# Second experts' weighted results added to the output by the scattering transfers, without a combining stage

### What is the reference?

```
scores = softmax(flat @ gate_w) + gate_b
_, topi = top_k(scores, 2)                        # two experts of 16 for each of 2048 tokens
weights = take_along_axis(flat @ gate_w, topi)    # the weight is the raw logit
per expert: the 320 tokens of the largest weight among those that chose it
    y = (silu(xs @ w1) * (xs @ w3)) @ w2 * weight
out = zeros.at[idxs].add(ys)                      # scatter add over all experts
out = out + mean over two shared experts of swiglu(flat)
x = x + out
```

### Which lines change?

- The weight of a token's choice rides along in its row: rows of `top_in` get 259 numbers, which are 256 values, token number, weight, token number again. GpSimd copies the weights into the rows before the first and before the second 16 scatters.
- SP stores `x` (with the shared experts' mean) to the output at the beginning of the experts' block. VectorE makes this `x` between its first four multiplications there.
- VectorE multiplies each result tile by the slots' weights while it takes it out of PSUM.
- GpSimd scatters each tile straight into the output; the transfer adds to what stands there. Numbers above 2047 are skipped. Unused slots carry such numbers.
- Two transfers that add to one output row must not overlap. So GpSimd waits until one expert's scatters have landed before it issues the next expert's. The third tile holds rows of two experts, and one token can stand in both; it is scattered twice, first the odd expert's half, then, after that has landed, the even one's, each time with the other half's numbers out of bounds.
- SP's loads of the next experts' rows now wait for both scatters of the third tile.
- `combine_top2`, `top_out` and its zeros are gone. The iota beside the first attention writes two columns instead of one.

```diff
+            eng.wait_ge(s_ix, 1)
+            eng.tensor_copy(z[:, :, ROW], w_k[:, 0, :]).then_inc(s_id2, 1)
             for n in range(NT):
                 dispatch(eng, 0, n)
             eng.wait_ge(s_s, 16 * NT)
-            eng.iota(z[:, :, D:ROW].bitcast(I32), pattern=[[P, NT], [0, 1]], base=N, channel_multiplier=1).then_inc(s_id2, 1)
-            eng.wait_ge(s_id2, 2)
+            eng.tensor_copy(z[:, :, ROW], w_k[:, 1, :]).then_inc(s_id2, 1)
+            eng.wait_ge(s_id2, 5)
...
                 def _(eng):
+                    for b in range(B):
+                        eng.wait_ge(s_res, b + 1)
+                        eng.dma_start(self.out[b].rearrange("(t p) d -> p t d", p=P), x[:, b * ST:(b + 1) * ST, :]).then_inc(s_out, 16)
                     for i in range(4, E1):
                         eng.wait_ge(s_y, 5 * ((i - 4) // 2 + 1))
                         self.load_expert_weights(eng, i)
                         eng.wait_ge(s_st[i % 2], 32 * (i // 2 - 1))
-                        eng.wait_ge(s_st3, 16 * (i // 2 - 1))
+                        eng.wait_ge(s_st3, 32 * (i // 2 - 1))
                         self.load_expert_rows(eng, XS, i)
...
                     def scatter(ids, rows, sem):
-                        eng.indirect_dma_start(out=YS, out_offset=bass.IndirectOffsetOnAxis(ap=ids.bitcast(U32), axis=0),
-                                               in_=rows, in_offset=None).then_inc(sem, 16)
+                        eng.indirect_dma_start(out=out, out_offset=bass.IndirectOffsetOnAxis(ap=ids.bitcast(U32), axis=0),
+                                               in_=rows, in_offset=None, bounds_check=N - 1, oob_is_err=False,
+                                               compute_op=ALU.add).then_inc(sem, 16)
+
+                    def scatter_third(i, part):
+                        scatter(third_id[:, i // 2 % 2, 2 * part:2 * part + 1], y3[:, i // 2 % 2, :], s_st3)
+
+                    eng.wait_ge(s_out, 16 * B)
                     for i in range(E1):
...
+                        pair = i // 2
+                        if i % 2 == 0:
+                            need(eng, s_st3, 32 * pair)
+                        else:
+                            eng.wait_ge(s_st[0], 32 * (pair + 1))
+                        for j in range(2):
+                            eng.wait_ge(s_yb, first_tile(i) + j + 1)
+                            scatter(xs[:, i % 4, j, D:ROW], ys[:, i % 2, j, :], s_st[i % 2])
+                        if i % 2 == 1:
+                            eng.wait_ge(s_yb, first_tile(i) + 3)
+                            scatter_third(i, 1)
+                            eng.wait_ge(s_st[1], 32 * (pair + 1))
+                            eng.wait_ge(s_st3, 32 * pair + 16)
+                            scatter_third(i, 0)
+                    eng.wait_ge(s_st3, 32 * (E1 // 2))
...
-                                to = ys[:, a % 2, j, :] if j < 2 else y3[:, a // 2 % 2, :]
-                                eng.tensor_copy(to, py[:, n % 2, 0:D]).then_inc(s_yb, 1)
+                                if j < 2:
+                                    to, weight = ys[:, a % 2, j, :], xs[:, a % 4, j, ROW:ROW + 1]
+                                else:
+                                    to, weight = y3[:, a // 2 % 2, :], third_id[:, a // 2 % 2, 1:2]
+                                eng.tensor_scalar(to, py[:, n % 2, 0:D], weight, None, ALU.mult).then_inc(s_yb, 1)
```

More of the change, by code:

```diff
@@ L516, in attention_turned @@
             if rows is not None:
[L517 to L519 removed]
+                blank = self.sb("blank", [P, 2, BLANK, ROW2], ctx=ctx)
+                s_id = self.sem("s_id", ctx)
                 s_bl = [self.sem("s_bl", ctx) for _ in range(2)]
@@ L1579, in route_and_share @@
                 counts, s_ix = self.top2_capacity(block, ctx, pt, lgG, asG, oh, scatter)
-                shared = self.shared(block, ctx, z, zT, common_out, scatter, s_ix, XS, YS)
+                shared = self.shared(block, ctx, z, zT, common_out, scatter, s_ix, XS, w_k)
                 @block.tensor
@@ L1863, in top2_capacity, with shared @@
         return parts, s_ix
-    def shared(self, block, ctx, z, zT, out, scatter, s_ix, XS, YS):
+    def shared(self, block, ctx, z, zT, out, scatter, s_ix, XS, w_k):
         t = self.t
@@ L2029, in experts @@
             s_st = [self.sem("s_st", ctx) for _ in range(2)]
-            s_st3 = self.sem("s_st3", ctx)
+            s_st3, s_res, s_out = (self.sem(n, ctx) for n in ("s_st3", "s_res", "s_out"))
+            out = self.out.rearrange("b s d -> (b s) d")
             LOADS = (3 + len(CAP_TILES) + 1) * 16
@@ L2158, in _ @@
                                 gated(i, m)
[L2159 to L2181, removed]
-                    eng.wait_ge(s_o, 16 * B)
-                @block.vector
-                def _(eng):
-                    do = Chain(eng, s_ch)
-                    for b in range(B):
-                        eng.wait_ge(s_g[b], 16 * TOPK)
-                        for k in range(TOPK):
-                            for n in range(b * ST, (b + 1) * ST):
-                                do(eng.scalar_tensor_tensor(out=x[:, n, :], in0=y[:, n, k, :], scalar=w_k[:, k, n:n + 1], in1=x[:, n, :],
-                                                            op0=ALU.mult, op1=ALU.add))
-                            do.wait()
-                        eng.sem_inc(s_b, 1)
+                                if i == 0:
+                                    add_common(m)
 def build(nc, t, out):
@@ L2228, in fetch @@
                 p.load_weights(eng, f["Wq"], f["Wk"], f["Wv"], f["bq"], f["bk"], f["bv"])
-            p.attention_turned(QS, KS, Z, fetch, landed, s_qk=s_qk, rows=(XS2, YS2))
+            p.attention_turned(QS, KS, Z, fetch, landed, s_qk=s_qk, rows=XS2)
             p.output(Z, False, p.x, p.x, Z, fetch=lambda eng: eng.wait_ge(p.s_w, 16 * 6))
@@ L2300, in build @@
             p.place_experts(ctx)
-            p.route_and_share(p.x, p.Z, zT, w_k, oh, scatter, XS2, YS2, common)
-            p.experts(XS2, YS2, common, p.x)
-            p.combine_top2(w_k, YS2, p.x)
+            p.route_and_share(p.x, p.Z, zT, w_k, oh, scatter, XS2, common)
+            p.experts(XS2, common, p.x)
         early.close()
```

58 lines of the change are left out of this document (28 added, 30 removed).

### What does the profiler show before the change?

One profiled execution on the slowest core, in us unless ns is written; L12 is line 12 of the kernel. 1 busy time (PEld: TensorE's weight loads), 2 busy tenths in 40 slices (PEclk: granted clock), 3 DMA queues, 4 the chain that ended last, 5 costly groups with the idle time before them and its releaser, 6 DMA issues. The chain is left out here.

```text
span 1715.4 us, 24392 instructions
## 1 busy us (share of the span) xinstructions
PE 1534.5 (89%) x8304; PEld 1020.2 (59%) x8304; DVE 1081.6 (63%) x2688; ACT 839.4 (49%) x1341; POOL 492.8 (29%) x325
## 2 busy tenths in 40 slices
PE   7899999989999996699956899899979999999992
PEld 4566666565644444489944555555634657777771
DVE  5699999754878758446566888888755440222223
ACT  3688888634566671322217787778522221111110
POOL 0112110004000000301116999999323234111110
PEclk9999999989999998899978999999979999999996
DMA  7444522015443314557746978898160012245434
GB/s 251 166 154 148 163 88 62 26 45 189 106 117 104 97 39 154 203 201 253 255 185 218 320 272 313 267 321 294 40 221 1 0 38 93 85 134 180 134 111 163
DMA packets 139208, 266.20 MB, mean 155 GB/s; under 512 B 25296, under 2 KB 69840, under 8 KB 129744
## 3 DMA queue, kind: packets, MB, share of 16 engines
q1 hardware_dynamic: 132896, 249.55, 44.1%
q0 software_dynamic: 5136, 14.06, 2.3%
q10 hardware_dynamic: 1056, 1.05, 0.2%
HBM read 206.98 MB, written 57.60 MB: 154 GB/s over the span
## 5 line engine op out<-in xcount | busy, mean ns | idle before, releaser
L669 DVE CUSTOM_DVE_ANT_0 X<-pS,M 128x512 f32<-128x512 f32 x512 | 340.7, 689 | 61.0 <-POOL M L596 38.9
L619 PE MATMUL pT<-ident,X 128*128 128x128 f32 x2048 | 305.6, 273 | 2.8 <-ACT PT L707 2.8
L610 PE MATMUL pS<-k,q 65*128 65x512 f32 (+1 forms) x512 | 254.6, 497 | 47.0 <-DVE mx L669 33.1
L596 POOL TENSOR_TENSOR M<-C,M 128x2048 f32<-128x2048 f32 x63 | 286.2, 4582 | 7.0 <-DMA M<-in_fside_Bx16xSxS 6.5
L619 PEld LDWEIGHTS pT<-ident,X 128*128 128x128 f32 x2048 | 254.0, 140 | 42.5 <-ACT X L697 3.8
L466 PE MATMUL pO<-PT,V 128*17 128x512 f32 x1536 | 200.6, 598 | 1.0 <-ACT OT L900 1.0
L610 PEld LDWEIGHTS pS<-k,q 65*128 65x128 f32 (+1 forms) x512 | 98.3, 192 | 165.5 <-DVE mx L669 101.2
L870 DVE TENSOR_REDUCE nm<-pS 128x1 fp32r<-128x512 f32 x256 | 163.7, 686 | 38.9 <-PE pS L810 29.6
L697 ACT ACTIVATE X<-X,nm 128x512 f32<-128x512 f32 x256 | 164.0, 712 | 24.9 <-POOL nm L579 24.7
L697 ACT ACTIVATE X<-X,mx 128x512 f32<-128x512 f32 x256 | 165.2, 716 | 3.4 <-DVE mx L669 3.1
L681 DVE COPY PT<-pT 128x1024 f32<-128x1024 f32 x128 | 156.1, 1220 | 6.7 <-PE pT L619 6.7
(11 more groups left out here) (317 smaller groups left out, 2145.9 us busy)
## 6 DMA issues: line engine op xcount, KB each, us to landing
M<-in_fside_Bx16xSxS SPq DMA_DIRECT2D x64, 1024.0 KB, 7.3
w<-in_L_ffn_ew SPq DMA_DIRECT2D x48, 512.0 KB, 5.3
w<-in_L_ffn_W SPq DMA_DIRECT2D x23, 1024.0 KB, 5.4
q<-q_stacks SPq DMA_DIRECT2D x192, 64.0 KB, 3.6
k<-k_stacks SPq DMA_DIRECT2D x128, 64.0 KB, 3.0
xs<-top_in SPq DMA_DIRECT2D x51, 128.5 KB, 2.3
k_stacks<-hi SPq DMA_DIRECT2D x24, 256.0 KB, 2.4
q_stacks<-hi SPq DMA_DIRECT2D x24, 256.0 KB, 2.0
```

The source lines that it names most:

```text
L596: eng.tensor_tensor(M[:, slot], C[:, b % 2], M[:, slot], ALU.subtract).then_inc(s_m, 1)
L610: eng.matmul(pS[:, qt % 2, :], of, by, start=True, stop=True).then_inc(s_s, 1)
L619: ins = eng.transpose(pT[:, kt, qt * P:(qt + 1) * P], X[:, t % 3, qt, kt * P:(kt + 1) * P], self.ident[:])
L669: eng.tensor_tensor_reduce(X[:, i % 3, qt, :], pS[:, qt % 2, :], M[:, slot, qt, :], 2.0 if not per_group else 1.0, HIGHEST if not per_grou ...
```

### What were the times without the change?

| | |
|---|---|
| time, median of 3 runs | 1716.94 us (1716.25 to 1717.53) |
| time of the profiled execution | 1717.3 us |
| its span in the profile | 1715.4 us |
| TensorE busy | 1534.5 us (89%) |
| VectorE busy | 1081.6 us (63%) |
| ScalarE busy | 839.4 us (49%) |
| GpSimd busy | 492.8 us (29%) |
| granted TensorE clock, mean of the span | 0.957 |

### What was predicted before the run?

TensorE bounds the experts' stage; the last 23.2 us hold none of its work. Net gain -20.5, dispatch +0.5 and adding +1.0 make -19.0: from 1716.94 to 1697.9 us, range 1694 to 1706.

### What happened to the run time?

Change in run time: -0.99%.

The changed kernel takes 1700.89 us (median of 4 runs, 1699.28 to 1701.71) where the kernel before took 1716.6 beside it: ratio 0.9901, 95% interval 0.9888 to 0.9913. That is faster, by 16 us: the interval leaves out 1. It is 3.0 above the 1697.9 that was predicted, inside the range.

What follows compares the result with a forecast made beforehand.

Steps and rivals of the forecast that it cites:

- The combining stage: Program's end, load of results, VectorE's additions and stores, without TensorE work: all 23.2 us were to go.
- x: Extra landing time of the third tile's two adding scatters together: taken as +1.0 us, between -1.0 and +3.8.
- well beyond 0.96 us: Sign that the prediction is wrong: GpSimd's scatter instructions growing well beyond their 0.96 us.
- The rule of the Trainium skill: Summing in the transfer runs at about half rate: x +1.4 or +2.9, time 1698.3 or 1699.8.
- The release: At the end, from a release to a GpSimd scatter: 0.28 us, read from the third tile's scatter before.
- The block's end: From the last scatter's landing through the block's barrier: 3.8 us, unchanged; span to end 6 to 8 after first scatter's landing.
- Dispatch: Slots ready to TensorE's start on the experts: weight copies ahead of the scatters add +0.5 us, ends 0 and +0.7.
- The experts' stage: SP's longer wait for the third tile's scatters does not reach TensorE: no stall while x stays below 4.3.
- The four additions and the four stores: Head of the experts' stage: additions of 1.22 us each and 512 KB stores fit into idle time, cost 0.
- Case 1: Rival: dear scatters, +4.0 us each, make SP's six waits reach TensorE; 1727.1 us, slower; chance 0.08.
- Case 3: Rival: scatters with mostly skipped numbers land at once, x = -1.0, first copy hidden; 1695.4 us; chance 0.12.
- case 4: Rival: skipped numbers still cost a written row each, x up to 3.8; 1700.7 us; chance 0.73 together with the forecast.

Runs made afterwards that it cites:

- e_plain: The changed kernel with scatters that still skip out-of-bounds numbers but write instead of add: 1698.27 us, ratio 0.9871 to the kernel before.
- e_add_all: The changed kernel with adding scatters without bounds checks, all 128 rows into a separate array: 1701.20 us, ratio 0.9891 to the kernel before.
- e_plain_all: The changed kernel with scatters that neither add nor check bounds, all rows written to a separate array: 1697.34 us, ratio 0.9869 to the kernel before.
- e_delay9: The changed kernel with nine GpSimd memsets between the third tile's two halves, in all pairs but the last: 1754.16 us, ratio 1.0204 to the kernel before.
- e_four_ids: The changed kernel with four slots instead of two for the third tile's numbers, so SP's row loads skip that wait: 1702.30 us, ratio 0.9907.

### Why was the prediction right, and where it was off?

- **The combining stage (-23.2).** Right. All of it went, and what took its place is the second scatter with its wait, and a longer block end.
- **x.** Taken +1.0, bounded by -1.0 and +3.8; measured 1.58 (2.70 + 3.68 against 2 x 2.4). The even half cost +1.28, the empty one +0.3, not 0. The bounds from one small load held; inside them the addition's 0.6 us on GpSimd was missing from the reasoning, and the reason for a small value, that at most half of the 128 rows move, did not hold: the extra is 1.39 us with 64 rows and 1.26 with 128. The prediction named "well beyond 0.96 us" as a sign that it is wrong; that sign came, 1.56. In the stage it cost nothing, since GpSimd has time there; at the end it is part of the first release below.
- **The rule of the Trainium skill**, "Collectives: The Full Stack", section "The bandwidth ceiling: the fold count and why AG ≠ RS ≠ AR": its estimate was a doubling of the time behind the instruction. The Trainium skill states the two reads and the half rate there for ReduceScatter in a ring of cores at large sizes; that it holds for one small transfer was the prediction's own step. The runs show 1.30 to 2.12 us for the even half (e_plain to the change) and 1.42 to 2.09 for a full tile, a factor of 1.5 to 1.6. By it the time was to be 1698.3 with the even half alone; its x of 1.4 is near the even half's 1.28, but half of that 1.28 lies in the instruction, of which the rule does not speak.
- **The release (0.28, twice).** This is the step that failed most: 1.03 and 0.83 us. The 0.28 was read from a scatter that itself carries the wait and finds GpSimd free. Ahead of the first, both are gone: the MOVE carries the wait, and GpSimd is busy with the scatter before until 1687.01. Either alone makes most of it: 0.80 with the MOVE and GpSimd free (e_plain), 0.91 with GpSimd busy and no MOVE (e_add_all), 0.28 with neither (e_plain_all). Ahead of the second, the wait for the landing is an instruction of its own, and 0.73 to 0.85 pass in all four kernels.
- **The block's end (3.8, "comes from one row").** 4.37, by the drain's 83 ns for each of eight more scatters, 0.66, less 0.1 in the short steps around the drain. With the second release and the even half's landing this puts the span's end 8.9 us behind the odd half's landing; the sign that the prediction named was 6 to 8.
- **Dispatch (+0.5).** The size is right by luck, the cause another. The first copy hid: from the slots to the first scatter, copy included, it is 0.79 us (1396.67 to 1397.46) against 1.04 (1397.12 to 1398.16 in the earlier trace rows). The second takes 0.49 where the iota took 0.18:

```profile
1396.97 0.21 POOL L1966 COPY Z<-w_k 128x16 f32<-128x16 f32 x1 [16.49 <-DVEq L1859]
...
1397.46 1.05 POOL L1951 DMA_INDIRECT top_in<-Z,scatter  x1 [0.28 <-POOL Z L1966]
```

```profile
1419.86 0.49 POOL L1970 COPY Z<-w_k 128x16 f32<-128x16 f32 x1 [1.83 <-DMA top_in<-Z,scatter]
```

```profile
1451.37 0.60 SPq L2008 DMA_DIRECT2D third_id<-top_in  x1
...
1452.65 1.87 PE L2099 MATMUL px<-ident,xs 128*128 128x128 f32 x6 [3.16 <-PEq L1575]
```

From the slots to the transposes it is 55.98 us instead of 55.78, so the dispatch itself grew by 0.2. The transposes began 0.25 earlier all the same, because the slots were ready 0.45 earlier; that moment lies between 1394.5 and 1399.2 in the profiles of the changed kernel and its variants, so this says nothing of the change. Then the clock was at 0.50 from 1452 on, where the kernel before held 1.00 to 1455. The transposes took 1.87 us instead of 1.19, and from them to expert 1's it is 10.74 us instead of 9.96: 0.78 was lost. Of the ten profiles with this dispatch and no filler eight show this early fall; e_add_all and e_delay9 show the late one, with the same idle time ahead of it (3.17 us in e_add_all, 3.16 in the change), and there the step takes 9.95. So this part is not shown to be the change's doing, and why the clock falls early in some executions stays open.
- **The experts' stage (no stall).** Right, by the reckoning given: SP's wait grew by 3.95 us against 2.7 + x = 3.7, and e_four_ids shows that it was off the path. The four additions and the four stores cost nothing: with the clock's fall as late as before, e_add_all, which has both, goes from the first expert's transposes to the second's in 9.95 us, the kernel before in 9.96.
- **The rivals.** Case 1's mechanism exists but its price of 4.0 for each half did not come. Its slope of 6 us per microsecond is too small: with the clock it is about 9 (6 x 1.5, from e_delay9). Case 3's empty scatters don't land at once, case 4's skipped rows don't cost a written row's time.

### What carries over to other kernels?

A stage that reads results back only to add them can be left to the scattering transfers: here an adding scatter of 128 rows costs 1.3 us more to its landing, 0.6 of it on GpSimd. What then counts is the length of the ordered chain behind the last product (wait, issue, landing, drain), so take scatters out of it, move them ahead, and ask what ends the block. Before adding a wait to a loop, work out the room to the consumer and test it with a delay of that size.

### What was not expected of the hardware?

- The block-end drain of GpSimd takes 83 ns for each indirect scatter of these blocks: 2662, 3315, 3317 and 3971 ns for 32, 40, 40 and 48. Left out, it gave 4.0 us back.
- An adding scatter holds GpSimd for 1.55 us whether its rows are skipped or not, and lands 1.3 us later than a plain one with 64 rows as with 128, 0.6 later with none.
- A scatter comes 0.28 us behind the release when it carries the wait itself, 0.73 to 0.85 behind it when an instruction ahead of it does (here with GpSimd free).
- 5.5 to 7.2 us without a product took the clock to 0.50 and cost some 3 us more behind each wait (17.1 in six); 3.2 us of spare products in place of a 3.2 us gap kept it at 1.00.
